# Reordering SyncE's issues within a step of an edge-attention kernel: flags ahead of the prep store, new features last

## The diff under test

In each step of SyncE's loop the load of the flags (two DMAs of 2 KB) moves from behind the store of the prep tile (288 KB) to ahead of it, and the load of a prep tile (64 KB and 4 KB) moves from the head of the step to its end. No instruction is added or removed, and no semaphore or wait is changed.

```diff
             load_flags(0)
             for t in range(FIRST, LAST + 1):
                 q = t + LEAD
-                if q + 2 > PREP_RING:
-                    load_prep(q + 2)
                 if t + 4 > 1:
                     load_records(t + 4)
                 if t == -2:
                     sp.wait_ge(masks_ready, 1)
                     sp.dma_start(tab_d[:, 0:3 * WIDE], c_tab[:, 0:3 * WIDE]).then_inc(masks_stored, 16)
                 load_mask(t + 2)
+                if t + 3 > 0:
+                    load_flags(t + 3)
                 if q - 2 > 1:
                     store_prep(q - 2)
-                if t + 3 > 0:
-                    load_flags(t + 3)
                 store_maxima(t)
                 store_sums(t - 2)
+                if q + 2 > PREP_RING:
+                    load_prep(q + 2)
                 if t == 0:
```

## What the kernel has to compute

```python
w_m = (efeat @ W_msg + b_msg).reshape(E, in_f, -1)
w_a = (efeat @ W_attn + b_attn).reshape(E, in_f, -1)
h_src = feat[src][:, :, None]
e1 = w_m * h_src
e2 = w_a * h_src
seg_max = jax.ops.segment_max(e2, dst, num_segments=N)
ex = jnp.exp(e2 - seg_max[dst])
denom = jax.ops.segment_sum(ex, dst, num_segments=N)
attn = ex / denom[dst]
ft = jax.ops.segment_sum(e1 * attn, dst, num_segments=N)
return ft.sum(axis=1)
# then: x = layernorm(x + that)
```

## Where the time went without the edit

| | |
|---|---|
| median of 3 runs | 1481.37 us (1479.8 to 1481.88) |
| the profiled execution's own time | 1482.14 us |
| its span in the trace | 1480.3 us |
| VectorE busy | 1425.8 us (96%) |
| TensorE busy | 1312.5 us (89%), mean granted clock 0.955 |
| ScalarE busy | 1052.7 us (71%) |
| GpSimd busy | 974.1 us (66%) |
| busy share of the DMA queue of SyncE (16 engines) | 34.3% |

### One profiled run, no edit

One profiled execution on the slowest core, in us unless ns is written; L12 is line 12 of the kernel. 1 busy time (PEld: TensorE's weight loads), 2 busy tenths in 40 slices (PEclk: granted clock), 3 DMA queues, 4 the chain that ended last, 5 costly groups with the idle time before them and its releaser, 6 DMA issues. The chain is left out here.

```text
span 1480.3 us, 21354 instructions
## 1 busy us (share of the span) xinstructions
PE 1312.5 (89%) x5815; PEld 686.6 (46%) x5815; DVE 1425.8 (96%) x1367; ACT 1052.7 (71%) x2121; POOL 974.1 (66%) x1017
## 2 busy tenths in 40 slices
PE   3559999999999999999999999999999999999820
PEld 2334555554455555544554554545545545454320
DVE  8879999999999999999999999999999999999568
ACT  5147777777777777777777777777777777666354
POOL 6778888888788788888888788888887400000083
PEclk9659999999999999999999999999999999999955
DMA  2244544444444454444444454444444422222152
GB/s 57 67 106 122 137 129 133 130 133 127 130 135 140 129 133 133 131 127 130 132 140 131 132 132 133 127 130 132 139 131 134 123 94 90 89 95 78 66 150 63
DMA packets 173661, 176.64 MB, mean 119 GB/s; under 512 B 47254, under 2 KB 130677, under 8 KB 173544
## 3 DMA queue, kind: packets, MB, share of 16 engines
q1 hardware_dynamic: 142344, 158.29, 34.3%
q0 software_dynamic: 31200, 17.00, 8.4%
HBM read 86.94 MB, written 88.11 MB: 118 GB/s over the span
## 5 line engine op out<-in xcount | busy, mean ns | idle before, releaser
L580 POOL DMA_INDIRECT split<-x_parts,edge_src x784 | 849.3, 1083 | 234.2 <-issue 224.8
L962 PE MATMUL bank_sum<-em,row_onehot 128*128 128x512 f32 x1744 | 843.7, 596 | 0.8 <-ACT sum_rows L780 0.8
L1250 DVE TENSOR_TENSOR em<-bank_prod,h_rows 128x1024 f32<-128x1024 f32 x440 | 517.5, 1223 | 9.2 <-PE bank_prod L950 8.2
L962 PEld LDWEIGHTS bank_sum<-em,row_onehot 128*128 128x128 f32 x1744 | 313.0, 190 | 199.8 <-issue 162.7
L1268 DVE TENSOR_TENSOR em<-em 128x1024 f32<-128x1024 f32 x220 | 270.0, 1228 | 2.3 <-ACT em L739 2.3
L950 PE MATMUL bank_prod<-w_rows,partsT 100*128 100x512 bf16 x880 | 268.0, 386 | 2.3 <-DVE em L1250 2.3
L1293 DVE TENSOR_TENSOR em<-em,bank_max 128x2048 f32<-128x2048 f32 x110 | 252.1, 2292 | 3.6 <-ACT node_max L771 3.6
L739 ACT ACTIVATE em<-em 128x2048 f32<-128x2048 f32 x110 | 210.7, 1916 | 0.9 <-DVE em L1293 0.9
L780 ACT COPY sum_rows<-bank_sum 128x512 f32<-128x512 f32 x218 | 127.8, 586 | 105.2 <-PE bank_sum L962 105.2
L747 ACT CAST partsT<-bank_t 96x512 bf16<-96x512 f32 x220 | 117.2, 583 | 81.7 <-PE bank_t L919 81.5
L950 PEld LDWEIGHTS bank_prod<-w_rows,partsT 100*128 100x128 bf16 x880 | 79.9, 100 | 188.2 <-issue 182.0
(11 more groups left out here) (229 smaller groups left out, 1200.4 us busy)
## 6 DMA issues: line engine op xcount, KB each, us to landing
sums<-sum_rows SPq DMA_DIRECT2D x110, 512.0 KB
rec<-split_records SPq DMA_DIRECT2D x220, 144.0 KB
split_records<-split SPq DMA_DIRECT2D x97, 288.0 KB
mask<-tile_table SPq DMA_DIRECT2D x110, 192.0 KB, 3.2
split<-x_parts,edge_src POOLq DMA_INDIRECT x784
rel<-tile_table SPq DMA_DIRECT2D x110, 64.0 KB
edge_feat<-in_features SPq DMA_DIRECT2D x97, 64.0 KB
flag<-tile_table SPq DMA_DIRECT2D x110, 2.0 KB
```

The lines of the kernel that those rows point to most:

```text
L580: return nc.gpsimd.indirect_dma_start(out, None, src, bass.IndirectOffsetOnAxis(idx, 0))
L962: mm = nc.tensor.matmul(sums_bank(t, g)[:, :], row_onehot[:, t % RING, g, :], em[:, t % RING, s * GROUPS + g, :, :, :].rearrange("p i m o ...
L1250: V.tensor_tensor(em[:, v, 2 * j:2 * j + 2, :, :, :].rearrange("p s i m o -> p s i (m o)"), bank_prod[j % 2][:, :, :].rearrange("p s (i x) ...
```

## Measured

Slower: a run takes 2.6% more time than it did.

The changed kernel takes 1519.48 us, median of 4 runs (1518.76 to 1520.46), beside 1481.34 us for the kernel before (4 runs). The ratio is 1.026, with a 95% interval from 1.0242 to 1.0277: slower by 38.1 us, where 2.5 us less were forecast.

What follows compares the result with a forecast made beforehand. VectorE was taken to bound the steady loop alone. At the start 0.95 + 0.9 + 0.4 = 2.25 us, with perhaps 0.3 us from tile 2, gave about 2.5 us less: 1478.9 us, range 1477.0 to 1481.0.

Steps and rivals of the forecast that it cites:

- The steady loop is VectorE's alone, so nothing changes there.: Steady loop, 150 to 1350 us: VectorE, busy 1199.62 of 1200 us, alone sets the pace; SyncE's issue order gains nothing.
- The start gets shorter by 2.25 us, with 0.3 us from the second tile.: VectorE's 6.99 us stall at the start: earlier tile 1 flags save 0.95 + 0.9 + 0.4 us, tile 2 flags perhaps 0.3.
- After that VectorE keeps the lead to the end.: After the start: VectorE is full and keeps its lead to the end, about 2.5 us in all.
- The strongest way to the other side.: First ten steps: store held back, gathers in another phase, a few slips of half a microsecond, about 1485 us; slower 0.05.

## Review

### Why the prediction was wrong

**The main cause of the measured outcome** is a collision of GpSimd with VectorE in nearly every step of the loop, brought on by a head start. The reordering lets VectorE come to its first subtraction of maxima (L1293, once per tile) some 4 us earlier (at 90.07 us instead of 94.10) while GpSimd starts when it did. From about 114 us on, the two subtractions of a prep tile on GpSimd (L600, L613) lie on VectorE's second weighting (L1268) and its maximum over chunks (L1283), which read both inputs from SBUF. L1268 takes 1.44 instead of 1.23 us, L1283 0.91 instead of 0.70, and the step 12.31 instead of 11.84 us. From 127.91 us to the last subtraction at 1211.8 us there are 88 steps: 88 x 0.47 = 41.4 us. The lead at that point was 131.33 - 127.91 = 3.4 us, and 41.4 - 3.4 = 38.0 us, beside 38.1 us measured. That the two agree to 0.1 us is in part luck: in the two traces themselves the last L1293 is 36.8 us later, as the step is 0.465 us longer (40.9 us in 88 steps), and three steps of the kernel before took 0.7 us more than the others, all together. Behind the last subtraction the steps of the changed kernel are 11.84 us again. VectorE's busy time rose alike, from 1425.8 to 1467.5 us.

That it is the phase and not the order of issues was shown from three sides. With the new order in the first steps only and the old one in the loop, the kernel took 1519.18 us. With the old order in the first steps and the new one in the loop it took 1481.43 us. And the whole new order with VectorE held back once at the start, by 14 fills of a spare tile, took 1481.34 us, though work was added. That it is the subtractions is read from the rows: they and the two VectorE instructions beside them get longer, while the others keep their lengths, and behind the last of them the step is 11.84 us again. With the new order and all but the first of every 16 features left out of them, and the gathers and transfers in place, the step was 11.84 us too and the kernel took 1476.72 us, in one run, but GpSimd lay in another phase there as well.

**The steady loop is VectorE's alone, so nothing changes there.** This is the step that failed. That VectorE is full held (1200.00 of 1200 us), and it shows that nothing else can be waited for; it doesn't show that its instructions keep their durations. I took the sum of their lengths as a constant, and it was 0.47 us per step higher. The reordering of the loop itself did cost nothing, as forecast: 1481.43 us with it.

**The start gets shorter by 2.25 us, with 0.3 us from the second tile.** The way to it was right, but one term was missing. The flags of tile 1 were issued 2.1 us earlier (74.89 us), near the 2.25 forecast for them. But from their issue to the first TensorE instruction that uses them it took 2.39 instead of 3.25 us (74.89 to 77.28, and 76.97 to 80.22), and that gave another 0.9 us. The likely reason is that the flags now go out ahead of the 288 KB of the prep store and not right behind it: with the flags alone moved that stretch was 2.69 us, with the load alone moved 3.32 us, one run each. So VectorE went on 2.9 us earlier. The rest came with the second tile, sized at 0.3 us: its flags went out at 81.98 instead of 84.92 us, and 0.36 and 1.01 us of idle time ahead of VectorE's instructions there are gone. Two instructions there already met the subtractions and took 0.35 us longer (the maxima over slots, L1275, 1.47 instead of 1.23 us, and over chunks, L1283, 0.80 instead of 0.69 us). At the first L1293 the lead was 4.0 us, where 2.5 were forecast.

**After that VectorE keeps the lead to the end.** At 0.47 us a step the lead of 3.4 us was gone after seven or eight steps. Where the phase stays good a lead is kept in part: with the prep load alone moved VectorE was 2.6 us ahead of the kernel before at the first L1293 and 1.4 us at the last, and the kernel took 1478.79 us beside 1481.08 us, one run each. The flags alone gave no lead at the first L1293 (94.56 us), so their 1479.60 us doesn't bear on this. With the new order and short subtractions, which leave work out, the lead was 3.3 us at the last L1293, and the kernel took 1476.72 us.

**The strongest way to the other side.** I named the gathers in another phase against VectorE, as a slip of a few of the first ten steps, 1485 us in all. The phase was the right suspect, but a phase that holds costs its price in every step, and not the gathers collide but the subtractions: a gather that begins under L1268 waits itself (1.97 instead of 0.94 us) and leaves the step at 11.84 us, as long as the steps without any gather at the end of the loop.

**What the trace of before showed already.** GpSimd waited for no semaphore in the loop, and yet its step had exactly VectorE's 11.84 us. In an undisturbed step at the start it takes 10.7 us (subtractions at 77.04 and 87.74 us). What tied it to VectorE were the gathers that begin under an instruction with two SBUF inputs: one per step under the first L1268 (1.08 instead of 0.94 us) and one under the second (1.97 us), in 86 steps between 130 and 1160 us; 10.7 + 0.14 + 1.03 = 11.87 us, near the step's 11.84. The added time ends each time as VectorE passes on to its next instruction: the gather at 710.56 us is held for 1.03 us, to 711.59, and L1283 begins at 711.61. After the change it is the same with the second subtraction, at 704.43 us: held for 0.96 us, to 705.39, and L1283 begins at 705.47. A second engine that keeps another's step without waiting for its semaphores is being held by something else, and how the two lie against each other is then part of the time. The Trainium skill, page "SBUF — State Buffer", section "Who interferes with whom", says that a VectorE instruction with two SBUF inputs contends with a GpSimd instruction that reads SBUF, since its second input comes through a read interface that both share, and that one with at most one SBUF input (outside some modes) doesn't. By that rule, the trace agrees: the subtractions take 0.44 us each under L1250 and L1260 with their PSUM input, and L613 takes 1.40 us under L1268 and L1283. The same page, section "SBUF: two separate sides", calls the shared port pair an exclusive lock that whoever starts first holds for the whole instruction, while the other side blocks fully. The trace is in keeping with that: L613 got through only as L1268 was ending, and VectorE lost less than a whole subtraction (0.44 us) each time, 0.23 us from start to start, where L600 still ran 0.37 us into L1268 and L613 0.36 us into L1283.

**Still open:** why the phase of the combined change holds. With the load alone the subtractions also met VectorE's run of two-input instructions once, at 99.4 us, and were clear of it a tile later. In the changed kernel they met it a tile earlier too (88.41 us, L600 1.18 and L613 0.86 us), which the load alone didn't bring (87.92 us, 0.43 us); whether that decides it, no run shows. Which of two phases a start leads to was read from traces and not derived; for the load alone I had expected the wrong one.

### What to carry to other kernels

An engine at 100% can still get slower: its time is a sum of durations, and those depend on what runs beside it. Before a change that shifts the start of a loop, look at where the second engine's instructions lie within the first one's step, and which of them both read SBUF; a small head start can move them onto each other for the rest of the run. If a change of no weight costs the same in every step, test the phase first: apply it to the first steps alone, to the loop alone, and with one delay at the start.

### What the hardware showed that I had not expected

- Two programs with the same instructions, one with 14 cheap ones more, differ by 38 us (1519.48 and 1481.34 us), and the one with more work is faster.
- Several phases are free of cost. The first subtraction began 4.07 us behind the start of L1293 in the kernel before, 2.80 us with the new order in the loop alone and with VectorE held back, 5.3 us with the flags alone, 6.6 us with the load alone, and each had a step of 11.84 us. At 9.9 us the step was 12.31 us.
- A phase holds once it has settled: from 127.91 us to the last subtraction at 1211.8 us, all 88 steps of the changed kernel were 12.30 to 12.31 us, and all behind it but the last 11.84 to 11.85 us.
- In these traces a GpSimd instruction that was held up went on as VectorE passed to its next one, gathers (indirect DMAs that GpSimd issues) included: each gather held up between 130 and 1160 us in the kernel before was let go within 0.1 us of that start, by its time over 0.94 us.
- The halves of a change needn't add up: one run each gave -1.5 us with the flags alone and -2.3 us with the load alone, and both together gave +38.1 us.
